# Attention weighed in four column quarters of the PE array: three key tiles and their GpSimd sum at once, in place of two key tiles with a ones column

## The chip, the cores and the metric

The kernel runs on one core of a Trainium2 chip. The metric is the device time of one execution in microseconds (us); lower is better. The core has the engines PE (TensorE), DVE (VectorE), ACT (ScalarE), POOL (GpSimd) and the queue engine SP.

## The reference

One layer over 2048 tokens of width 1024: an embedding with low-rank additions, a layer norm and causal attention with 32 heads of width 32, and then a feed-forward layer with routed low-rank additions. The change is in the attention:

```python
qkv = hidden_states @ w_attn + b_attn
q, k, v = jnp.split(qkv, 3, axis=-1)
...
scores = jnp.einsum('bqhd,bkhd->bhqk', q, k) * SCALE
...
scores = jnp.where(causal[None, None], scores + bias[None], -jnp.inf)
attn = jax.nn.softmax(scores, axis=-1)
out = jnp.einsum('bhqk,bkhd->bqhd', attn, v).reshape(B, S, HIDDEN)
```

The kernel treats the 2048 tokens as one sequence per head (one batch row), so each head has 16 query tiles and 16 key tiles of 128.

## The kernel before

Stages follow one another: embedding, the product for q, k and v, attention, the projection, the feed-forward layer. Everything here is about `phase_attention` (lines 613 to 994) and the plan that orders it, `HeadPlan` (line 534).

**Slots.** A head has 40 slots. A slot is one key tile of 128 keys against one group of 512 queries; the four groups come from the last (16 key tiles) to the first (4 key tiles), so 16 + 12 + 8 + 4. The last four key tiles of a group lie on the diagonal: of those only the columns from `masked_columns` on (0, 128, 256, 384) are worked. Per slot PE computes the scores into one of three PSUM buffers `p_t` (`key_scores`, L946, on the diagonal with a bf16 mask matmul, L949), ACT takes the exponential into one of 20 tiles `pt` (L846).

**Weighing.** `weigh` (L974) multiplies the exponentials with the values. `vs` holds per key tile 33 columns: a one and the head's 32 values, so that row 0 of the output is the sum of the exponentials. Even key tiles go to columns 0 to 32 of the array (PSUM partitions 0 to 32 of `p_o`), odd ones to columns 64 to 96; both run at the same time. Queries are cut into two pieces of 256. In the first group of queries a product with zeros (`none`, L964) opens the odd side. The matmuls are fp32; each stands in the trace as two records. The work is done in bursts of four slots, `LAG` = 8 slots later:

```python
return self.LAG + self.BATCH - 1 if (s + 1) % self.BATCH == 0 else None
```

**Output.** ACT copies the two halves of `p_o` to `ot` (L855, two copies), PE turns `ot` by four transposes into a score buffer (`turn_out`, L914), DVE adds the halves (L756), takes the reciprocal of the sum (L761) and multiplies (L767).

**Work for the next head.** Beside this, PE computes 40 score pieces of the next head (`score`, L899, mask L902) into one of three buffers `p_s`, shared with the outputs, and DVE takes their maximum (L750). For each half of the queries DVE then forms the rows of maxima (L785, L790, L795), PE turns them (`turn_rows`, L908), ACT copies (L863), and SP moves them by DMA into the query tile that the next head reads.

**What sets the order.** Each engine's program is written out, head by head and slot by slot: `AT` gives the slot in which each of the 40 pieces stands, `HeadPlan` places the turns three slots after the last piece of a half and the outputs twelve slots after the end of a group. Engines take their instructions in this order and wait on semaphores (`exp_done`, `pv_done`, `item_used`, `w_made`, ...). POOL does nothing in the attention but set a few tables at its start.

Of the kernel before, what the change touches and what calls it, by code (L numbers as in the profile page):

```python
# [6 lines left out]
F32 = mybir.dt.float32  # L7
# [6 lines left out]
P = 128  # L14
# [11 lines left out]
H = 32  # L26
HD = D // H
VC = HD + 1
ODD = 64
# [325 lines left out]
def phase_qkv(nc, a, xh, xl, ident):  # L355


    with ExitStack() as ctx:
# [12 lines left out]
        v_out = [sb(f"v_out{k}", [P, P // HD, TB, VC]) for k in range(2)]  # L371
# [19 lines left out]
        v_ones = sem("v_ones")  # L391
# [24 lines left out]
        def _(sp):  # L416
# [37 lines left out]
        def _(act):  # L454
# [5 lines left out]
            def results(i, b):  # L460
                for k in range(NB):
                    if b < 2:
                        act.wait_ge(y_biased, NB * (3 * i + b) + k + 1)
                        after(act, qk_stored[k], 32 * (2 * i + b))
                        act.activation(y_h[k][:], y[k % 2][:], ACT.Copy).then_inc(y_high, 1)
                    else:
                        act.wait_ge(vt_done, NB * i + k + 1)
                        after(act, v_stored[k % 2], 16 * (2 * i + k // 2))
                        turned = p_vt[k % 2][:].rearrange("p t (a d) -> p t a d", a=P // HD)
                        act.activation(v_out[k % 2][:, :, :, 1:VC].rearrange("p a t d -> p t a d"), turned, ACT.Copy).then_inc(v_full, 1)  # L470
# [3 lines left out]
        def _(dve):  # L474
            for k in range(2):
                dve.memset(v_out[k][:, :, :, 0:1], 1.0).then_inc(v_ones, 1)
# [54 lines left out]
class HeadPlan:  # L531
# [5 lines left out]
    BATCH = 4  # L537
    PIECE = 256
    RAW = 20
    HALVES = 2  # L540
    BUFS = 3
    AT = (0, 0, 1, 3, 4, 4, 6, 7, 9, 9, 10, 11, 12, 13, 13, 15, 15, 18, 18, 18,
          19, 21, 21, 22, 23, 23, 24, 24, 26, 27, 30, 30, 30, 31, 31, 34, 34, 35, 36, 36)

    def __init__(self):
# [20 lines left out]
        assert n % self.BATCH == 0 and self.LAG % self.BATCH == 0 and self.BATCH % 2 == 0  # L566
        assert all((x + 1) % self.BATCH == 0 for x in self.ends)

    def batch(self, s):

        return self.LAG + self.BATCH - 1 if (s + 1) % self.BATCH == 0 else None
# [39 lines left out]
def phase_attention(nc, a, o, ident):  # L611
# [11 lines left out]
    NI = len(plan.items)  # L623
# [5 lines left out]
    OR = ODD + VC  # L629
    HQ = NT // 2  # L630
    FAR_BELOW = -3.0e38
    with ExitStack() as ctx:  # L632
# [7 lines left out]
        vs = [sb(f"vs{b}", [P, NT, VC]) for b in range(3)]  # L640
# [27 lines left out]
        exp_done = sem("exp_done")  # L668
        pv_done = sem("pv_done")
# [18 lines left out]
        def _(sp):  # L688
# [26 lines left out]
            def period(h, b):  # L715
                if isinstance(h, int) and h == H - 1:
                    return
                if not (isinstance(h, int) and h + 2 >= H):

                    after_plainly(sp, passed, st_done, N * h)  # L720
                    after_plainly(sp, passed, pv_done, N * h)
# [6 lines left out]
        def _(pool):  # L728
# [5 lines left out]
            for k in range(2):  # L734
                step.link(pool.memset(ot[k][:], 0.0))
            step.link(pool.memset(none[:], 0.0))
            pool.sem_inc(tables_made, 1)

        @block.vector
        def _(dve):  # L740
# [11 lines left out]
            def output(x, n, d, buf):  # L752

                got = p_s[buf][:, 0:QG * OC].rearrange("p (q a d) -> p q d a", q=QG, a=2)[:, :, 0:VC, :]
# [3 lines left out]
            def share_of(h, x, d):  # L758

                dve.wait_ge(item_used, d + 1)  # L760
                dve.reciprocal(share[:], osum[:, :, 0]).then_inc(osum_made, 1)  # L761

            def share_out(h, x, d):

                g = plan.groups[x[1]]
                dve.wait_ge(osum_made, NG * h + x[1] + 1)
                dve.tensor_tensor(o[:, QG * g:QG * g + QG, bass.ds(h * HD, HD)], osum[:, :, 1:VC],  # L767
# [43 lines left out]
            def period(h, b):  # L811
                more = not (isinstance(h, int) and h == H - 1)
                items = plan.period(h)
                for s in range(N):
# [23 lines left out]
        def _(act):  # L838
            def exponentials(h, b, s):
# [3 lines left out]
                if exists(before[0]):  # L843
                    after(act, pv_done, N * before[0] + before[1] + 1)
# [20 lines left out]
            act.wait_ge(tables_made, 1)  # L865
# [21 lines left out]
        def _(pe):  # L887
# [22 lines left out]
            def turn_out(h, x, buf):  # L910
                u = x[1]
                after_plainly(pe, passed, ot_copied, 2 * (NG * h + u + 1))
# [39 lines left out]
            def weigh(h, b, at):  # L952
# [3 lines left out]
                u, g, _ = plan.slots[at]  # L956
                if at == 0:
                    pe.wait_ge(v_in[b], (h - b) * 16 + 48)
                if plan.slots[at][2] == 0:
                    after(pe, ot_copied, 2 * (NG * h + u - 1))  # L960
                after(pe, exp_done, N * h + at + plan.BATCH)
                for e in range(at, at + plan.BATCH, 2):
                    if plan.slots[e][2] == 0 and g == 0:
                        pe.matmul(p_o[u % 2][ODD:ODD + VC, 0:P], vs[b][:, 0, :], none[:], start=True, stop=False)  # L964
                    for p0 in range(0, HALF, plan.PIECE):
                        for s in (e, e + 1):
                            k = plan.slots[s][2]
                            c = masked_columns(g, k)
                            lo, hi = max(p0, c), p0 + plan.PIECE
                            if lo >= hi:  # L970
                                continue
                            first = k < 2 and lo == c and not (g == 0 and k == 1)
                            to = ODD * (k % 2)
                            last = pe.matmul(p_o[u % 2][to:to + VC, lo:hi], vs[b][:, k, :], pt[s % plan.RAW][:, lo:hi], start=first,  # L974
                                             stop=(k >= QG * g + QG - 2 and hi == HALF))
                            if hi == HALF:
                                last.then_inc(pv_done, 1)
# [16 lines left out]
            for s in range(N - plan.LAG, N, plan.BATCH):  # L994
                weigh(H - 1, (H - 1) % 3, s)
# [494 lines left out]
```

## Time and profile before

| | |
|---|---|
| median of 3 runs | 2486.81 us (2486.78 to 2489.68) |
| the profiled execution | 2484.03 us |
| its span, first to last instruction | 2482.3 us |
| PE busy | 2380.0 us (96%) |
| DVE busy | 1313.4 us (53%) |
| ACT busy | 947.4 us (38%) |
| POOL busy | 175.4 us (7%) |
| mean granted PE clock | 0.978 of full speed |

Busy time is the union of an engine's instructions over the span. A matmul's end is modelled and includes its way through the array, so neighbouring matmuls overlap; what a matmul costs is read from the start of one to the start of the next. The attention fills the span from about 700 to 2000 us.

### The profile page before, as it was taken

Reading aid. Unit: us, or ns where it says so; the run is one execution under the profiler, and the core shown is the slowest. Engines: PE = TensorE matmul, PEld = TensorE weight load, DVE = VectorE, ACT = ScalarE, POOL = GpSimd, SP = SyncE. Lnnn points to the kernel's source line nnn. Section 1 sums busy time; section 2 is a strip of 40 time slices with the busy share of each in tenths; the row PEclk is TensorE's granted clock in tenths of the full one; section 3 lists DMA queues with packets and bytes.
Section 4 is the critical chain, followed back from the end, with each engine's and each line's share of the span. In section 5 each row is a group of like instructions: output and inputs, shape, how many; then the busy total and the mean of one; then the engine's idle time right before and its main releaser. Section 6 shows DMA issues by size and latency. Waiting matters only on the chain. (4 is left out here: it accounts for less than half of the span.)

```text
span 2482.3 us, 37446 instructions
## 1 busy us (share of the span) xinstructions
PE 2380.0 (96%) x13888; PEld 1670.0 (67%) x13888; DVE 1313.4 (53%) x2720; ACT 947.4 (38%) x1888; POOL 175.4 (7%) x180
## 2 busy tenths in 40 slices
PE   6789999999969999999999999999999989979999
PEld 5668888888745565656566566556566568858887
DVE  6832222222256666666666666666666444454444
ACT  2211111111125665656555665656566630121110
POOL 5400000000000000000000000000000022211111
PEclk9989999999969999999999999999999989989999
DMA  5533232332351212222121213222121031130000
GB/s 165 175 124 103 93 94 87 105 106 89 93 104 32 62 32 62 48 46 62 32 62 32 62 32 62 47 47 60 34 62 32 2 111 42 51 103 34 34 34 34
DMA packets 70132, 166.81 MB, mean 67 GB/s; under 512 B 10460, under 2 KB 27868, under 8 KB 63708
## 3 DMA queue, kind: packets, MB, share of 16 engines
q1 hardware_dynamic: 62952, 140.82, 21.6%
q0 software_dynamic: 7040, 24.12, 3.3%
q8 instruction: 88, 1.44, 0.2%
q14 instruction: 52, 0.43, 0.1%
HBM read 105.11 MB, written 59.28 MB: 66 GB/s over the span
## 5 line engine op out<-in xcount | busy, mean ns | idle before, releaser
L750 DVE TENSOR_REDUCE top<-p_s 128x1 f32<-128x512 f32 (+3 forms) x1280 | 720.3, 606 | 348.6 <-PE p_s L902 281.3
L846 ACT ACTIVATE pt<-p_t 128x512 f32<-128x512 f32 (+3 forms) x1280 | 617.6, 534 | 495.9 <-PE p_t L946 285.6
L974 PE MATMUL p_o<-pt,vs 128*33 128x256 f32 (+1 forms) x4608 | 558.6, 371 | 0.0
L946 PE MATMUL p_t<-qs,ks 100*128 100x512 f32 (+3 forms) x1280 | 475.5, 413 | 1.4 <-DMA qs<-turned 0.6
L899 PE MATMUL p_s<-ks,qs 100*128 100x512 f32 (+3 forms) x1280 | 448.6, 405 | 20.5 <-DMA qs<-rows_scratch 20.5
L974 PEld LDWEIGHTS p_o<-pt,vs 128*33 128x33 f32 x4608 | 257.4, 110 | 211.8 <-issue 31.3
L946 PEld LDWEIGHTS p_t<-qs,ks 100*128 100x128 f32 x1280 | 239.9, 192 | 148.1 <-issue 103.5
L99 PE MATMUL p_y<-xh,wq_h 128*128 128x512 f32 x768 | 302.7, 394 | 9.9 <-DVE wq_l L484 9.9
L101 PE MATMUL p_y<-xh,wq_l 128*128 128x512 f32 x768 | 300.1, 391 | 0.0
L100 PE MATMUL p_y<-xl,wq_h 128*128 128x512 f32 x768 | 299.6, 390 | 0.0
L899 PEld LDWEIGHTS p_s<-ks,qs 100*128 100x128 f32 x1280 | 248.9, 198 | 48.1 <-issue 20.7
L497 DVE TENSOR_SCALAR y<-p_y,qkv_bias 128x512 f32<-128x512 f32 x96 | 71.8, 749 | 311.7 <-PE p_vt L510 195.4
L99 PEld LDWEIGHTS p_y<-xh,wq_h 128*128 128x128 f32 x768 | 144.8, 188 | 39.5 <-DVE wq_l L484 10.3
L101 PEld LDWEIGHTS p_y<-xh,wq_l 128*128 128x128 f32 x768 | 144.6, 188 | 30.7
L100 PEld LDWEIGHTS p_y<-xl,wq_h 128*128 128x128 f32 x768 | 144.8, 189 | 29.5
L855 ACT ACTIVATE ot<-p_o 33x512 f32<-33x512 f32 x256 | 149.8, 585 | 4.7 <-PE p_o L974 1.5
L470 ACT ACTIVATE v_out<-p_vt 128x512 f32<-128x512 f32 x32 | 19.3, 606 | 305.5 <-PE p_vt L510 302.9
L902 PE MATMUL p_s<-ident_b,mask_b 128*128 128x128 bf16 x512 | 118.9, 235 | 0.0
L949 PE MATMUL p_t<-mask_b,ident_b 128*128 128x128 bf16 x512 | 118.5, 231 | 0.0
L99 PE MATMUL p_f<-wf_h,x_h 128*128 128x512 f32 x256 | 104.8, 409 | 5.9 <-DVE wf_l L1326 5.9
L1076 POOL COPY o_now<-o 128x1024 f32 (+1 forms) x16 | 16.6, 1038 | 1317.4 <-POOLq L632 1311.5
L99 PE MATMUL p_e<-wp_h,a_h 128*128 128x512 f32 x256 | 102.7, 401 | 6.8 <-DVE a_l L1117 4.0
(151 smaller groups left out, 2355.4 us busy)
## 6 DMA issues: line engine op xcount, KB each, us to landing
qs<-qh_scratch SPq DMA_DIRECT2D x64, 256.0 KB
ks<-kh_scratch SPq DMA_DIRECT2D x64, 256.0 KB
wq_raw<-in_w_qkv POOLq DMA_DIRECT2D x24, 512.0 KB, 4.4
v_scratch<-v_out SPq DMA_DIRECT2D x32, 264.0 KB, 2.4
vs<-v_scratch SPq DMA_DIRECT2D x32, 264.0 KB
h_scratch<-w_row SPq DMA_DIRECT2D x16, 512.0 KB, 4.3
qh_scratch<-y_h SPq DMA_DIRECT2D x32, 256.0 KB, 2.7
ql_scratch<-y_l SPq DMA_DIRECT2D x32, 256.0 KB, 3.3
```

What stands on the lines that cost most here:

```text
L99: pe.matmul(out, ah, bh, start=start, stop=False)
L100: pe.matmul(out, ah, bl, start=False, stop=False)
L101: return pe.matmul(out, al, bh, start=False, stop=stop)
L497: dve.tensor_scalar(y[k % 2][:], p_y[k][:], bias[:, b, bass.ds(i, 1)], ATT_SCALE if b == 0 else 1.0, ALU.add, ALU.mult).then_inc(y_biased, 1)
L750: dve.tensor_reduce(top[:, t, c // CHUNK:c // CHUNK + 1], p_s[buf][:, 0:width], AX_X, ALU.max).then_inc(item_used, 1)
L846: act.activation(pt[s % plan.RAW][:, c:], p_t[(N * h + s) % plan.BUFS][:, c:], ACT.Exp).then_inc(exp_done, 1)
L855: act.activation(ot[u % 2][at:at + VC, :], p_o[u % 2][at:at + VC, :], ACT.Copy).then_inc(ot_copied, 1)
L899: last = pe.matmul(p_s[buf][:, c - c0:c - c0 + n], qs[b][0:KR, base:base + P], ks[b][0:KR, c:c + n], start=True, stop=(c + n <= base))
L902: last = pe.matmul(p_s[buf][:, base - c0:base - c0 + P], mask_b[:], ident_b[:], start=False, stop=True)
L946: last = pe.matmul(p_t[(N * h + s) % plan.BUFS][:, c:], ks[b][0:KR, k * P:(k + 1) * P], qs[b][0:KR, g * HALF + c:(g + 1) * HALF], start=Tr ...
L949: last = pe.matmul(p_t[(N * h + s) % plan.BUFS][:, c:c + P], ident_b[:], mask_b[:], start=False, stop=True)
L974: last = pe.matmul(p_o[u % 2][to:to + VC, lo:hi], vs[b][:, k, :], pt[s % plan.RAW][:, lo:hi], start=first, stop=(k >= QG * g + QG - 2 and ...
```

## The change

- The values lose their ones column: `vs`, `v_out` and the DRAM scratch have 32 columns per key tile.
- The 40 slots are cut into 15 **chunks** of three key tiles within a group (6, 4, 3 and 2 chunks; the last of a group has one, three, two and one tile). The three tiles go to column quarters 0, 1 and 2 of the array (partitions 0, 32 and 64 of `p_o`).
- The fourth quarter takes a product of a single ones column with the sum of the chunk's tiles. POOL makes that sum in one of five tiles `acc` (`gather`, two adds for three tiles); a chunk of one tile takes the tile itself.
- The bursts are named by `BURSTS`: eight of one chunk, three of two, eleven in all; each stands behind the score of the slot eight after its last tile. Before `weigh` PE waits for POOL's sum (`acc_made`).
- In the first group of queries two products with zeros (128 and 256 columns) open quarters 1 and 2.
- ACT copies `p_o` to `ot` in one piece of 97 partitions. DVE takes the reciprocal straight from the transposed sums in PSUM, and adds three parts in place of two.
- `AT` has other slots, so some pieces, one turn (29 in place of 27) and what stands around them move.
- In the q, k, v stage two memsets and a wait for the ones column go.

```diff
+    CHUNKED = 3
+    ACCS = 5
...
-    AT = (0, 0, 1, 3, 4, 4, 6, 7, 9, 9, 10, 11, 12, 13, 13, 15, 15, 18, 18, 18,
...
+    AT = (2, 2, 2, 3, 4, 4, 6, 7, 9, 9, 9, 11, 11, 12, 15, 15, 15, 16, 16, 18, 19, 21, 22, 22, 23, 23, 23, 26, 26, 26, 28, 29, 31, 32, 32, 34, 34, 36, 36, 36)
+    BURSTS = ((0,), (1,), (2,), (3,), (4, 5), (6,), (7,), (8, 9), (10,), (11, 12), (13, 14))
...
+        for burst in self.BURSTS:
+            at = self.chunks[burst[-1]][-1] + self.LAG
+            self.beside[at % n] = (at // n, burst)
...
+            def gather(h, i):
...
+                to = acc[(NC * h + i) % plan.ACCS]
+                after(pool, pv_done, NC * h + i - plan.ACCS + 1)
+                pool.wait_ge(exp_done, N * h + slots[1] + 1)
+                if cols[0] < cols[1]:
+                    pool.tensor_copy(to[:, cols[0]:cols[1]], tiles[0][:, cols[0]:cols[1]])
+                two = pool.tensor_tensor(to[:, cols[1]:], tiles[0][:, cols[1]:], tiles[1][:, cols[1]:], ALU.add)
+                if plan.whole[i]:
+                    two.then_inc(acc_step, 1)
+                    pool.wait_ge(acc_step, sum(plan.whole) * h + sum(plan.whole[:i + 1]))
+                    pool.wait_ge(exp_done, N * h + slots[2] + 1)
+                    pool.tensor_tensor(to[:, cols[2]:], to[:, cols[2]:], tiles[2][:, cols[2]:], ALU.add).then_inc(acc_made, 1)
...
-                dve.tensor_reduce(osum[:], got, AX_X, ALU.add).then_inc(item_used, 1)
...
-                dve.reciprocal(share[:], osum[:, :, 0]).then_inc(osum_made, 1)
...
+                dve.reciprocal(share[:], got[:, :, SUM]).then_inc(osum_made, 1)
+                dve.tensor_reduce(osum[:], got[:, :, 0:SUM].rearrange("p q (a d) -> p q d a", a=3), AX_X, ALU.add).then_inc(item_used, 1)
...
-                for at in (0, ODD):
-                    act.activation(ot[u % 2][at:at + VC, :], p_o[u % 2][at:at + VC, :], ACT.Copy).then_inc(ot_copied, 1)
+                act.activation(ot[u % 2][:], p_o[u % 2][0:OR, :], ACT.Copy).then_inc(ot_copied, 1)
...
+                if plan.summed[i]:
+                    pe.wait_ge(acc_made, sum(plan.summed) * h + sum(plan.summed[:i + 1]))
+                    total = acc[(NC * h + i) % plan.ACCS]
+                else:
+                    total = pt[slots[0] % plan.RAW]
+                for p0 in range(0, HALF, plan.PIECE):
+                    hi = p0 + plan.PIECE
+                    for j, s in enumerate(slots):
+                        c = masked_columns(g, plan.slots[s][2])
+                        if max(p0, c) < hi:
+                            pe.matmul(p_o[u % 2][HD * j:HD * j + HD, max(p0, c):hi], vs[b][:, plan.slots[s][2], :],
+                                      pt[s % plan.RAW][:, max(p0, c):hi], start=(opens and p0 == c == 0),
+                                      stop=(hi == HALF and plan.last_in(i, j)))
+                    c = masked_columns(g, k0)
+                    if max(p0, c) < hi:
+                        last = pe.matmul(p_o[u % 2][SUM:SUM + 1, max(p0, c):hi], ones[:], total[:, max(p0, c):hi],
+                                         start=(opens and p0 == 0), stop=(hi == HALF and plan.last_in(i, 0)))
+                last.then_inc(pv_done, 1)
...
-                    if plan.batch(s) is not None:
-                        hh, at = back(h, s, plan.batch(s), N)
-                        weigh(hh, b if hh == h else (b + 2) % 3, at)
                     key_scores(h, b, s)
+                    if s in plan.beside:
+                        late, burst = plan.beside[s]
+                        for i in burst:
+                            weigh(h - late, (b - late) % 3, i)
```

How the programs of two engines read before and after, at three places. First PE, in slots 7 to 11 of a head, where the first key tiles of the longest group are weighed; `p_t` are the scores of a slot, `p_s` pieces of the next head or outputs, `p_o` the weighing. Before:

```order
L946 MATMUL p_t<-qs,ks 128x512 x2
L899 MATMUL p_s<-ks,qs 128x512 x2
L946 MATMUL p_t<-qs,ks 128x512
L899 MATMUL p_s<-ks,qs 128x512
L974 MATMUL p_o<-pt,vs 33x256 x8
L946 MATMUL p_t<-qs,ks 128x512
L899 MATMUL p_s<-ks,qs 128x256
L902 MATMUL p_s<-ident_b,mask_b 128x128
L914 MATMUL p_s<-ident,ot 128x97 x4
```

Now:

```order
L975 MATMUL p_t<-qs,ks 128x512 x2
L928 MATMUL p_s<-ks,qs 128x512 x3
L975 MATMUL p_t<-qs,ks 128x512
L1006 MATMUL p_o<-pt,vs 32x256 x3
L1011 MATMUL p_o<-acc,ones 1x256
L1006 MATMUL p_o<-pt,vs 32x256 x3
L1011 MATMUL p_o<-acc,ones 1x256
L975 MATMUL p_t<-qs,ks 128x512
L928 MATMUL p_s<-ks,qs 128x256
L931 MATMUL p_s<-ident_b,mask_b 128x128
```

Eight matmuls for four key tiles (four pairs) became eight for three key tiles and their sum (two fours), one slot earlier and behind that slot's score.

Second DVE, around the first half's rows of maxima and the output of the longest group (slots 26 to 29; `peak` and `w_hl` are the maxima and their negatives, `share` and `osum` the output). Before:

```order
L750 TENSOR_REDUCE top<-p_s 128x1 x16
L785 TENSOR_REDUCE peak<-top 128x8
L790 TENSOR_SCALAR w_hl<-peak 128x8
L795 SCALAR_TENSOR_TENSOR w_hl<-peak,w_hl 128x8
L750 TENSOR_REDUCE top<-p_s 128x1 x2
L756 TENSOR_REDUCE osum<-p_s 128x132
L761 RECIPROCAL share<-osum 128x4
L767 TENSOR_TENSOR o<-osum,share 128x4x32
```

Now:

```order
L786 TENSOR_REDUCE top<-p_s 128x1 x17
L818 TENSOR_REDUCE peak<-top 128x8
L792 RECIPROCAL share<-p_s 128x4
L793 TENSOR_REDUCE osum<-p_s 128x128
L823 TENSOR_SCALAR w_hl<-peak 128x8
L800 TENSOR_TENSOR o<-osum,share 128x4x32
L828 SCALAR_TENSOR_TENSOR w_hl<-peak,w_hl 128x8
```

The second instruction on `w_hl`, for which PE's turn waits, stood ahead of the output; now it stands behind the whole of it.

Third PE, at that turn (L908 before, L937 now, `p_s<-ident,w_hl`). Before:

```order
L974 MATMUL p_o<-pt,vs 33x256 x8
L946 MATMUL p_t<-qs,ks 128x128
L949 MATMUL p_t<-mask_b,ident_b 128x128
L899 MATMUL p_s<-ks,qs 128x512
L902 MATMUL p_s<-ident_b,mask_b 128x128
L908 MATMUL p_s<-ident,w_hl 16x128
L914 MATMUL p_s<-ident,ot 128x97 x4
L946 MATMUL p_t<-qs,ks 128x512 x3
```

Now:

```order
L943 MATMUL p_s<-ident,ot 128x97 x4
L975 MATMUL p_t<-qs,ks 128x512
L928 MATMUL p_s<-ks,qs 128x512
L975 MATMUL p_t<-qs,ks 128x512
L1006 MATMUL p_o<-pt,vs 32x256 x3
L1011 MATMUL p_o<-acc,ones 1x256
L1006 MATMUL p_o<-pt,vs 32x256 x3
L1011 MATMUL p_o<-acc,ones 1x256
L928 MATMUL p_s<-ks,qs 128x384
L931 MATMUL p_s<-ident_b,mask_b 128x128
L937 MATMUL p_s<-ident,w_hl 16x128
```

The output's transposes stood right behind the turn; now they stand ahead of it, with two slots' scores, two pieces and a burst in between.

## Rows read from the trace of the kernel before

**Rows 1.** Stretches: from:to, length, PE, PEld, DVE, ACT, POOL busy us, PEclk, DMA

```profile
1300.00:1500.00 200.00, 200.00 (x1383) 120.06 (x1384) 133.21 (x292) 120.31 (x252) 0.00 (x0) 1.00 0.23 48
```

**Rows 2.** Groups by shape, PE, 690 to 1930 us: busy, mean ns, idle before

```profile
L899 PE MATMUL p_s<-ks,qs 100*128 100x512 f32 x877 | 354.8, 440 | 20.5 <-DMA qs<-rows_scratch 20.5
...
L914 PE MATMUL p_s<-ident,ot 97*128 97x97 f32 x476 | 59.6, 248 | 0.0
...
L908 PE MATMUL p_s<-ident,w_hl 128*16 128x128 f32 x62 | 17.1, 277 | 1.1 <-DVE w_hl L795 1.1
```

**Rows 3.** Timeline, PE, bursts of 16 and of 12 records: start us, us

```profile
1308.03 1.92 PE L974 MATMUL p_o<-pt,vs 128*33 128x256 f32 x16
1309.88 0.33 PE L946 MATMUL p_t<-qs,ks 100*128 100x128 f32 x1
...
1324.11 1.48 PE L974 MATMUL p_o<-pt,vs 128*33 128x256 f32 x12
1325.53 0.50 PE L946 MATMUL p_t<-qs,ks 100*128 100x512 f32 x1
1325.87 0.39 PE L899 MATMUL p_s<-ks,qs 100*128 100x512 f32 x1
```

**Rows 4.** Timeline, PE, the zeros of two neighbouring heads and plain scores

```profile
1327.70 0.30 PE L964 MATMUL p_o<-none,vs 128*33 128x128 f32 x1
...
1367.07 0.39 PE L946 MATMUL p_t<-qs,ks 100*128 100x512 f32 x1
1367.29 0.39 PE L899 MATMUL p_s<-ks,qs 100*128 100x512 f32 x1
1367.61 0.30 PE L964 MATMUL p_o<-none,vs 128*33 128x128 f32 x1
```

**Rows 5.** Groups by shape, POOL, whole span

```profile
L1279 POOL TENSOR_TENSOR rest<-o,f_bias 128x1024 f32<-128x1024 f32 x16 | 45.2, 2828 | 198.1 <-DVE out L1369 189.2 <-DMA f_bias<-in_b_base 9.0
L1086 POOL TENSOR_TENSOR h_in<-h_in,p_bias 128x1024 f32<-128x1024 f32 x16 | 38.7, 2417 | 125.5 <-DMA h_in<-h_scratch 125.5
...
L1076 POOL COPY o_now<-o 128x1024 f32 x12 | 12.5, 1038 | 0.0
...
L1275 POOL COPY norm_now<-norm 128x2 f32<-128x2 f32 x4 | 0.7, 182 | 20.0 <-POOLq L1021 20.0
```

**Rows 6.** Timeline, DVE and POOL, feed-forward stage

```profile
2247.15 0.80 DVE L1316 TENSOR_SCALAR xn<-o,norm_now 128x1024 f32<-128x1024 f32 x1
...
2247.42 2.80 POOL L1279 TENSOR_TENSOR rest<-o,f_bias 128x1024 f32<-128x1024 f32 x1 [25.65 <-DVE out L1369]
...
2248.31 0.31 DVE L1345 TENSOR_TENSOR z<-p_z,z_half 128x144 f32<-128x144 f32 x1
...
2248.65 1.60 DVE L1347 TENSOR_TENSOR logit<-z,r_bias 128x15 f32<-128x15 f32 x1
```

**Rows 7.** One line, L1347: times, duration ns min/median/max, first and last start

```profile
L1347 DVE TENSOR_TENSOR logit<-z,r_bias x16: 174/1601/1700, 2234.0 to 2466.0; 128x15 f32<-128x15 f32 x16
```

**Rows 8.** Groups by shape, DVE, 690 to 1930 us

```profile
L750 DVE TENSOR_REDUCE top<-p_s 128x1 f32<-128x512 f32 x875 | 564.2, 684 | 126.6 <-PE p_s L902 63.2 <-PE p_s L899 61.3
L750 DVE TENSOR_REDUCE top<-p_s 128x1 f32<-128x384 f32 x125 | 69.4, 555 | 72.9 <-PE p_s L902 72.3
...
L756 DVE TENSOR_REDUCE osum<-p_s 128x132 f32<-128x264 f32 x119 | 50.9, 428 | 66.2 <-PE p_s L914 65.8 <-issue 0.4
...
L767 DVE TENSOR_TENSOR o<-osum,share 128x128 f32<-128x128 f32 x118 | 34.4, 292 | 4.1
L761 DVE RECIPROCAL share<-osum 128x4 f32<-128x4 f32 x119 | 21.2, 178 | 4.1
L790 DVE TENSOR_SCALAR w_hl<-peak 128x8 fp32r<-128x8 f32 x62 | 10.6, 172 | 2.1
L795 DVE SCALAR_TENSOR_TENSOR w_hl<-peak,w_hl 128x8 fp32r<-128x8 f32 x62 | 10.4, 168 | 2.1
```

**Rows 9.** Groups by shape, ACT, 690 to 1930 us

```profile
L855 ACT ACTIVATE ot<-p_o 33x512 f32<-33x512 f32 x240 | 140.4, 585 | 3.0
```

More of the change, by code:

```diff
@@ L27 @@
 HD = D // H
-VC = HD + 1
-ODD = 64
+SUM = 3 * HD
 QG = 4
@@ L565, in __init__, with last_in @@
         assert max(t for t, _ in self.items) < n
[L566 to L571, printed above, removed]
+        self.chunks = []
+        for u in range(NG):
+            own = [i for i, x in enumerate(self.slots) if x[0] == u]
+            self.chunks += [own[i:i + self.CHUNKED] for i in range(0, len(own), self.CHUNKED)]
+        self.chunk_of = {s: i for i, x in enumerate(self.chunks) for s in x}
+        self.summed = [len(x) > 1 for x in self.chunks]
+        self.whole = [len(x) == self.CHUNKED for x in self.chunks]
+        assert [i for x in self.BURSTS for i in x] == list(range(len(self.chunks)))
+        self.beside = {}
+        for burst in self.BURSTS:
+            at = self.chunks[burst[-1]][-1] + self.LAG
+            self.beside[at % n] = (at // n, burst)
+    def last_in(self, i, j):
+        u = self.slots[self.chunks[i][0]][0]
+        return not any(len(x) > j and self.slots[x[0]][0] == u for x in self.chunks[i + 1:])
     def pieces(self, u):
@@ L733, in _, with period @@
                                          pattern=[[1, P]], channel_multiplier=-1))
-            for k in range(2):
-                step.link(pool.memset(ot[k][:], 0.0))
+            step.link(pool.memset(ones[:], 1.0))
             step.link(pool.memset(none[:], 0.0))
             pool.sem_inc(tables_made, 1)
+            def gather(h, i):
+                slots = plan.chunks[i]
+                cols = [masked_columns(*plan.slots[s][1:]) for s in slots]
+                tiles = [pt[s % plan.RAW] for s in slots]
+                to = acc[(NC * h + i) % plan.ACCS]
[10 more added lines that the diff above has]
+                else:
+                    two.then_inc(acc_made, 1)
+            def period(h, _):
+                for i in range(NC):
+                    if plan.summed[i]:
+                        gather(h, i)
+            heads(pool, period)
         @block.vector
@@ L950, in key_scores, with weigh @@
                 last.then_inc(st_done, 1)
-            def weigh(h, b, at):
+            def weigh(h, b, i):
                 if not exists(h):
                     return
-                u, g, _ = plan.slots[at]
-                if at == 0:
+                slots = plan.chunks[i]
+                u, g, k0 = plan.slots[slots[0]]
+                opens = k0 == 0
+                if slots[0] == 0:
                     pe.wait_ge(v_in[b], (h - b) * 16 + 48)
[L959 to L977, printed above, removed]
@@ new lines, in weigh @@
+                if opens:
+                    after(pe, ot_copied, NG * h + u - 1)
+                pe.wait_ge(exp_done, N * h + slots[-1] + 1)
+                if opens and g == 0:
+                    for j in (1, 2):
+                        pe.matmul(p_o[u % 2][HD * j:HD * j + HD, 0:j * P], vs[b][:, 0, :], none[:, 0:j * P], start=True, stop=False)
+                if plan.summed[i]:
+                    pe.wait_ge(acc_made, sum(plan.summed) * h + sum(plan.summed[:i + 1]))
+                    total = acc[(NC * h + i) % plan.ACCS]
+                else:
+                    total = pt[slots[0] % plan.RAW]
@@ L993, in _ @@
             heads(pe, period)
-            for s in range(N - plan.LAG, N, plan.BATCH):
-                weigh(H - 1, (H - 1) % 3, s)
+            for s in sorted(plan.beside):
+                if plan.beside[s][0]:
+                    for i in plan.beside[s][1]:
+                        weigh(H - 1, (H - 1) % 3, i)
             for i, (x, n, d) in enumerate(tail(plan)):
```

46 lines of the change are left out of this document (20 added, 26 removed).

## The prediction

> **What bounds the kernel now.** I looked first at the stretches: in the attention PE is busy 200 of 200 us at a granted clock of 1.00 (the 2.4 GHz level), with DVE at 133 (67%), ACT at 120 (60%) and POOL at nothing [rows 1]. A busy PE can hide waits, so I read the idle columns of its groups next: over 31 heads the pieces lose 20.5 us to DMAs, the turns 1.1 us to DVE and the output's transposes nothing [rows 2]. PE therefore waits for nobody; a head costs the sum of its matmuls' distances. The zeros of neighbouring heads start at 1327.70 and 1367.61: a head lasts **39.91 us** [rows 4]. Whatever PE sheds here is gained, until another engine is late.
>
> **Streaming.** A burst of 16 records lasts from 1308.03 to the next score at 1309.88, so 1.85 us; one of 12 lasts 1.42 [rows 3]. A matmul is two records, which I call passes. The long burst has 8 passes of 256 columns on the even side, the short one 6 there and on the odd side 2 of 256 and 4 of 128. The difference is 0.43 for two passes: **0.215 us per pass of 256**, and 1.85 - 8 x 0.215 = 0.13 fixed. The short burst fits its even side (6 x 0.215 + 0.13 = 1.42), not the columns of both sides (they would give 0.63 of the long burst's 1.72, so 1.21), so the two sides run independently, each at its own pace. Before, a head's busier side has 6 bursts of 8 passes and 4 of 6: 72. Now the busiest quarter has 5 x 4 + 1 = 21 passes in the longest group (the last chunk is half a width, one pass's worth), 12 + 3 = 15 in the next, 8 + 2 = 10, and 4 + 1 = 5: 51. If four quarters run as freely as two sides, 21 passes go: **-4.52 us** a head. The zeros for quarters 1 and 2 fit beside quarter 0.
>
> **The eleventh burst.** Its fixed 0.13, and its edges: a score in front of a burst takes 0.32 (1367.29 to 1367.61), not the 0.22 of 1367.07 to 1367.29 [rows 4], and the first score behind one 0.34 (1325.53 to 1325.87) [rows 3]. Together **+0.34**. PE alone would need 39.91 - 4.52 + 0.34 = 35.73 us a head.
>
> **POOL's sums.** No row shows an add of 512 columns. The nearest, L1086 with 1024, has a mean of 2.417 us [rows 5]: in proportion 1.21; with the 0.18 of a two-column copy as its fixed part [rows 5], 1.30. I take 1.24. A head has 25 adds, 17 of 512 columns, 10,880 columns in all, and four copies of 128: 26 to 29 us by these ends, I say **27**, against 35.7. A chunk's two adds end some 2.5 us behind the second exponential; the burst stands 8 slots (7 us) behind the last. So PE's wait for `acc_made` costs nothing while POOL keeps up; without this cover everything on PE's queue would wait, scores too.
>
> **DVE against POOL.** This is the new wait. In the feed-forward stage L1347, an addition of 15 columns with both inputs in SBUF, starts at 2248.65 under POOL's add and ends at 2250.25, just behind that add (2250.22) [rows 6]; over 16 executions it takes 0.17 at best, 1.60 at the median [rows 7]. L1345, with one input in PSUM, passes under the same add in 0.31 [rows 6]. In the other direction the POOL add L1279, begun inside DVE's L1316, takes 2.80 [rows 6], 0.4 above L1086. So a DVE instruction with two SBUF inputs stands still until POOL's add is done. In the attention that is L767 (4 a head) and L795 (2 a head) [rows 8]; the maxima L750 read PSUM. POOL adds 27 of some 37 us, so a hit waits half of 1.24 in the mean: 0.45 each, 2.7 us of DVE a head.
>
> The Trainium skill, SBUF — State Buffer, "Who interferes with whom", makes the pair of ports that both engines share an exclusive lock, held for the whole instruction, and counts a `tensor_scalar` in a two-port mode among its takers as well. By that the two L790-type instructions a head wait too, 0.9 us more of DVE; the trace does not show one under a POOL add.
>
> Where does PE feel it? At the first half's turn. The second `w_hl` instruction now stands behind the output of the longest group, so the chain from that output's transposes to the turn is 0.25 (L914) [rows 2] + 0.18 (L761) + 0.56 (384 elements, as the L750 row of 384) + 0.17 (L790) + 0.29 (L767) + 0.17 (L795) [rows 8] + some 0.15 of steps = 1.77 us, with two instructions that POOL can hold. PE has between the two 3 scores x 0.22, a burst of 4 passes and its edges (0.86 + 0.34) and a piece of 384 columns with its mask (some 0.25, an estimate from the plain 0.22): 2.1 us. Free of POOL, the turn is on time; with both held for 1.24, 2.15 us late. I take 0.75 each, above the mean since the chunks are full there: **+1.2** a head. The second half's turn has no output in front of it, and slack: 0.
>
> **Pieces.** `AT` now bunches three pieces in six slots and up to five in two neighbours. DVE (26.6 us a head [rows 1], +0.5 for four wider sums, +2.7) then works 30 of 37 us, and a piece of 0.22 on PE needs 0.6 on DVE, with three buffers. Before, bunches of three cost nothing [rows 2]; six waits of one L750 each (0.68 [rows 8], less its own 0.22) would be 2.8. I take **+0.5**, nearer the row that shows nothing.
>
> **Without effect.** ACT loses four copies of 0.585 [rows 9], 2.3 us of 24 a head, off the path. The memsets, the narrower values and SP's loads (two heads ahead) are covered by a busy PE; without that cover they are parts of a microsecond each.
>
> **Sum.** 39.91 - 4.52 + 0.34 + 1.2 + 0.5 = 37.43, so 2.48 us a head, 79 us in 32. The profiled execution, 2484.03, becomes 2405; the median stands 2.8 above it: **2408 us**.
>
> **Rivals.**
> - *Nothing waits.* POOL's adds fall between the six DVE instructions, and the bunches cost nothing. For it: today's zero waits. Against it: L1347's median. 4.18 x 32 = 134: 2353.
> - *Three at once is not three times.* The quarters start one after another and share feeds, so that a pass takes longer. Two sides show nothing of the kind. A pass a quarter of the way from the free 0.215 to the 0.43 of two pairs in turn, 0.27, gives 51 x 0.27 = 13.8 for 15.5, +0.34: 1.4 a head, with waits half hidden 0.7: 2464. The Trainium skill, TensorE: Matmul & The Clock Gate, "Measured speedup vs the span model", has 2.38 times for three column tiles; by that a pass would be 0.215 x 3 / 2.38 = 0.27.
> - *POOL becomes the bound.* An add takes 0.4 longer, as L1279 against L1086 [rows 5]: 37 us a head, DVE held longer too: 38.5 to 39.5, 2442 to 2474. It turns slower only from 0.5 more on each of 25 adds.
> - *Slower: four quarters run as two pairs.* Place: every burst. A pass of the four then takes 0.43: 51 x 0.43 = 21.9 for 15.5, +0.34, so +6.8 a head: 2705. It decides from 0.30 per pass on, where 51 passes cost what 72 did. For it: the trace shows no more than two sides at once. Against it: those two don't disturb each other.
> - *Slower: DVE loses the pair twice.* POOL's next add starts before the waiting DVE does: 1.24 more for each of six, 7.4 of DVE a head, the turn 2.5 later and pieces behind it: 40 to 42, 2490 to 2550. L1347 can't tell: POOL had one add there.
>
> **Numbers.** Forecast 0.48, nothing waits 0.19, a slower pass 0.08, POOL's bound 0.12, pairs 0.06, the pair lost twice 0.07. A measurement of this kernel can tell about 0.2% (5 us) from no change. Faster takes the first three and most of the fourth, 0.84; slower the last two, 0.13; same 0.03. From 2352 (nothing waits, at its end) to 2465 (a slower pass, most of POOL's bound) about 2 in 10 is left out.
>
> **What would show it.** Passes of L1006 and L1011 in fours at 0.215; bursts of eight matmuls at 0.99; a head of 37.4 us. L937 idle for L828 near 1.2 a head; L800 and L828 above 0.29 and 0.17, up to 1.5; POOL near 27 us a head; no idle on `acc`. The prediction is wrong if bursts are longer than 1.1 us, if PE waits for L765, or if L937 waits for nothing.

## The result, and the profile after

The changed kernel takes **2360.2 us** (median of three, 2359.83 to 2360.45) against 2486.81 before: a ratio of 0.9487, 95% interval 0.9466 to 0.9509. The forecast was 2408 in a range of 2352 to 2465; the time lies inside it, near its lower end, close to the rival in which nothing waits (2353). The direction is right, and 79 of the 127 us gained were forecast; what is not right in the working are its two terms for waits, the turn and the pieces.

The profiled execution took 2359.83 us with a span of 2358.1, 124.2 less than the one before. In this text a head's length in a run is the distance from the first exponential of its third head to that of its 29th, over 26. Before it is 39.93, now **35.96 us**. 32 x 3.97 = 127, so the whole difference is in the attention.

First the stretch of [rows 1] (from:to, length, busy us of PE, PEld, DVE, ACT, POOL, granted clock, DMA), then groups of PE by shape from 690 to 1800 us (busy, mean ns | idle before them), which answer to [rows 2]:

```profile
1300.00:1500.00 200.00, 199.99 (x1845) 121.62 (x1845) 151.03 (x321) 122.44 (x256) 158.67 (x159) 1.00 0.28 58
```

```profile
L1006 PE MATMUL p_o<-pt,vs 128*32 128x256 f32 x3808 | 378.4, 385 | 0.0
L1011 PE MATMUL p_o<-acc,ones 128*1 128x256 f32 x1426 | 365.3, 378 | 0.0
L928 PE MATMUL p_s<-ks,qs 100*128 100x512 f32 x868 | 338.0, 444 | 20.2 <-DMA qs<-rows_scratch 20.0 <-DVE osum L793 0.2
...
L937 PE MATMUL p_s<-ident,w_hl 128*16 128x128 f32 x61 | 16.9, 277 | 1.1 <-DVE w_hl L828 1.1
```

PE is as full as before at the same granted clock of 1.00. The bursts wait for neither ACT nor POOL, and the turn (L937) has the same 1.1 us in all as L908 had, in both kernels a single wait, before 800 us. That is the first sign of the miss: the prediction wanted 1.2 us here in every head. POOL now works 158.67 of 200 us, or 28.5 of a head's 35.96.

The timeline of PE around that turn (start us, us, engine, line, operation) answers to [rows 3] as well:

```profile
1108.46 0.50 PE L943 MATMUL p_s<-ident,ot 97*128 97x97 f32 x4
...
1109.62 0.42 PE L1006 MATMUL p_o<-pt,vs 128*32 128x256 f32 x3
1109.64 0.59 PE L1011 MATMUL p_o<-acc,ones 128*1 128x256 f32 x2
1109.86 0.39 PE L1006 MATMUL p_o<-pt,vs 128*32 128x256 f32 x3
...
1110.29 0.39 PE L1006 MATMUL p_o<-pt,vs 128*32 128x256 f32 x3
1110.61 0.44 PE L928 MATMUL p_s<-ks,qs 100*128 100x384 f32 x1
1110.90 0.23 PE L931 MATMUL p_s<-ident_b,mask_b 128*128 128x128 bf16 x1
1110.97 0.27 PE L937 MATMUL p_s<-ident,w_hl 128*16 128x128 f32 x1
```

Three matmul records of the tiles and the one of the sums start within 0.02 us, and the next such four 0.21 to 0.24 later: the four quarters run side by side, each pass at the 0.215 of before. The burst lasts from 1109.62 to the score at 1110.61: 0.99 us, as predicted. The turn follows the mask piece without a gap.

Now the two engines that can hold each other up, in the same place: DVE's and POOL's timelines, and then their groups by shape, 690 to 1800 us ([rows 5 to 8] of before).

```profile
1109.56 0.53 DVE L793 TENSOR_REDUCE osum<-p_s 128x128 f32<-128x384 f32 x1
1110.00 0.16 DVE L823 TENSOR_SCALAR w_hl<-peak 128x8 fp32r<-128x8 f32 x1
1110.12 0.29 DVE L800 TENSOR_TENSOR o<-osum,share 128x128 f32<-128x128 f32 x1
1110.33 0.16 DVE L828 SCALAR_TENSOR_TENSOR w_hl<-peak,w_hl 128x8 fp32r<-128x8 f32 x1
```

```profile
1108.38 0.29 POOL L759 COPY acc<-pt 128x128 f32<-128x128 f32 x1
1108.63 0.74 POOL L760 TENSOR_TENSOR acc<-pt 128x256 f32<-128x256 f32 x1
1109.45 0.46 POOL L765 TENSOR_TENSOR acc<-acc,pt 128x128 f32<-128x128 f32 x1
1110.55 1.28 POOL L760 TENSOR_TENSOR acc<-pt 128x512 f32<-128x512 f32 x1 [0.65 <-ACT pt L877]
```

```profile
L800 DVE TENSOR_TENSOR o<-osum,share 128x128 f32<-128x128 f32 x117 | 55.5, 475 | 3.0
L828 DVE SCALAR_TENSOR_TENSOR w_hl<-peak,w_hl 128x8 fp32r<-128x8 f32 x61 | 10.8, 178 | 1.1
L823 DVE TENSOR_SCALAR w_hl<-peak 128x8 fp32r<-128x8 f32 x61 | 10.2, 167 | 1.1
```

```profile
L760 POOL TENSOR_TENSOR acc<-pt 128x512 f32<-128x512 f32 x270 | 346.6, 1284 | 172.0 <-ACT pt L877 170.9 <-PE p_o L1011 0.9
L765 POOL TENSOR_TENSOR acc<-acc,pt 128x512 f32<-128x512 f32 x240 | 307.4, 1281 | 30.7 <-ACT pt L877 14.3
```

The two instructions that I expected POOL to hold, L800 and L828, stand at 1110.12 and 1110.33. POOL's last add before them ended at 1109.91 (1109.45 + 0.46), the next begins at 1110.55: they fall into POOL's idle time, in this and in every head. The three POOL instructions ahead of the gap show why it idles there. They belong to the chunk of slots 25 to 27, which lies on the diagonal, so its copy and adds have 128, 256 and 128 columns and not 512. L828 takes 0.16 at this turn; at the second half's turn it stands under a POOL add and takes 0.20. Of the four L800 of a head two are free (0.29) and two are held, with means of 0.68 and 0.64, and each of them in all of the 27 heads from the third on. One of the held, DVE and then POOL:

```profile
1127.44 0.66 DVE L800 TENSOR_TENSOR o<-osum,share 128x128 f32<-128x128 f32 x1
```

```profile
1126.66 1.29 POOL L760 TENSOR_TENSOR acc<-pt 128x512 f32<-128x512 f32 x1
```

So DVE does lose time to POOL's adds, about 0.8 us a head; the first experiment shows what PE loses by it.

### The profile page after: what moved, and what is told of

Its sections match the earlier page's. It is cut to its first block and busy times, and to the rows that moved or that the text cites. A ratio compares the mean times of both kernels' runs of the same rounds, so it can differ in the third digit from the quotient of the medians.

```text
span 2358.1 us, 43052 instructions
## 1 busy us (share of the span) xinstructions
PE 2254.8 (96%) x15680; PEld 1607.7 (68%) x15680; DVE 1324.4 (56%) x2718; ACT 880.9 (37%) x1760; POOL 1090.4 (46%) x1107
## 5 line engine op out<-in xcount | busy, mean ns | idle before, releaser
L786 DVE TENSOR_REDUCE top<-p_s 128x1 f32<-128x512 f32 (+3 forms) x1280 | 713.5, 605 | 258.8 <-PE p_s L931 164.5
L760 POOL TENSOR_TENSOR acc<-pt 128x512 f32<-128x512 f32 (+3 forms) x416 | 472.2, 1135 | 177.3 <-ACT pt L877 176.2
L928 PE MATMUL p_s<-ks,qs 100*128 100x512 f32 (+3 forms) x1280 | 450.4, 417 | 20.2 <-DMA qs<-rows_scratch 20.0
L975 PE MATMUL p_t<-qs,ks 100*128 100x512 f32 (+3 forms) x1280 | 462.3, 405 | 1.5 <-ACT pt L877 1.1
L765 POOL TENSOR_TENSOR acc<-acc,pt 128x512 f32<-128x512 f32 (+3 forms) x384 | 421.7, 1098 | 42.7 <-ACT pt L877 15.1
L1006 PE MATMUL p_o<-pt,vs 128*32 128x256 f32 (+1 forms) x4608 | 421.4, 373 | 1.4 <-POOL acc L765 1.4
L1011 PE MATMUL p_o<-acc,ones 128*1 128x256 f32 (+1 forms) x1600 | 395.2, 374 | 0.0
L928 PEld LDWEIGHTS p_s<-ks,qs 100*128 100x128 f32 x1280 | 240.5, 197 | 128.4 <-issue 57.9
L1006 PEld LDWEIGHTS p_o<-pt,vs 128*32 128x32 f32 x4608 | 186.1, 109 | 79.7 <-issue 35.4
L446 POOL DMA_DIRECT2D wq_raw<-in_w_qkv x24 | 12.7, 532 | 447.4 <-DVE wq_l L479 429.3
L1011 PEld LDWEIGHTS p_o<-acc,ones 128*1 128x1 f32 x1600 | 104.7, 82 | 61.7
L1318 POOL TENSOR_TENSOR rest<-o,f_bias 128x1024 f32<-128x1024 f32 x16 | 45.2, 2825 | 197.0 <-DVE out L1408 188.0
```

What stands on the lines that cost most here:

```text
L760: two = pool.tensor_tensor(to[:, cols[1]:], tiles[0][:, cols[1]:], tiles[1][:, cols[1]:], ALU.add)
L765: pool.tensor_tensor(to[:, cols[2]:], to[:, cols[2]:], tiles[2][:, cols[2]:], ALU.add).then_inc(acc_made, 1)
L786: dve.tensor_reduce(top[:, t, c // CHUNK:c // CHUNK + 1], p_s[buf][:, 0:width], AX_X, ALU.max).then_inc(item_used, 1)
L928: last = pe.matmul(p_s[buf][:, c - c0:c - c0 + n], qs[b][0:KR, base:base + P], ks[b][0:KR, c:c + n], start=True, stop=(c + n <= base))
L975: last = pe.matmul(p_t[(N * h + s) % plan.BUFS][:, c:], ks[b][0:KR, k * P:(k + 1) * P], qs[b][0:KR, g * HALF + c:(g + 1) * HALF], start=Tr ...
L1006: pe.matmul(p_o[u % 2][HD * j:HD * j + HD, max(p0, c):hi], vs[b][:, plan.slots[s][2], :], pt[s % plan.RAW][:, max(p0, c):hi], start=(opens ...
```

## Experiments

Each time is a median in rounds beside the kernel before, which took 2486 to 2488 us there; the ratio is to that, with its 95% interval.

**POOL's sums left out.** The fourth quarter reads a constant tile, `flat`, that is filled once.

```
-  if plan.summed[i]:
-      pe.wait_ge(acc_made, sum(plan.summed) * h + sum(plan.summed[:i + 1]))
-      total = acc[(NC * h + i) % plan.ACCS]
-  else:
-      total = pt[slots[0] % plan.RAW]
+  total = flat if plan.summed[i] else pt[slots[0] % plan.RAW]
...
-  heads(pool, period)
```

> Leaves out POOL's sums: the fourth quarter reads a constant tile, so the denominators are not those of the reference. My theory (PE's distances are the whole head, POOL and its hold on DVE cost PE nothing): 2354 to 2361 us, at most 0.2 us a head less than the changed kernel's 2360. Rival (POOL's sums cost the 1.7 us a head that the prediction gave them, and something else gained more): about 2305 us.

Measured: 2356.42 (2356.12 to 2358.17), ratio 0.9472 [0.9456, 0.9488]; head 35.88.

```profile
1300.00:1500.00 200.00, 200.00 (x1841) 122.58 (x1840) 146.42 (x322) 122.47 (x257) 0.00 (x0) 1.00 0.28 58
```

POOL's sums cost 4 us of 2360, 0.08 a head. DVE loses 4.6 us in 200 to them (151.03 against 146.42), about 0.8 a head where I had 2.7. The turn itself doesn't change: with no POOL add in the attention it starts 0.07 behind the mask piece, as in the changed kernel (L932 and L938 here are L931 and L937 there).

```profile
1328.12 0.23 PE L932 MATMUL p_s<-ident_b,mask_b 128*128 128x128 bf16 x1
1328.19 0.27 PE L938 MATMUL p_s<-ident,w_hl 128*16 128x128 f32 x1
```

**The fourth quarter left almost empty.**

```
-  if max(p0, c) < hi:
-      last = pe.matmul(p_o[..][SUM:SUM + 1, ..], ones[:], total[..], ..)
+  if opens and max(p0, c) < hi:
+      last = pe.matmul(p_o[..][SUM:SUM + 1, ..], ones[:], flat[..], ..)
```

> Leaves out the fourth quarter's matmul in all but the first chunk of each group, where it reads a constant tile; POOL still makes its sums and PE still waits for them. My theory (four quarters run as freely as two sides): the same time, 2355 to 2364 us. Rival (quarters share a feed, a pass of four is slower than one of three): 2340 us or less, bursts of three shorter than 0.95 us.

Measured: 2361.91 (2361.26 to 2363.74), ratio 0.9497 [0.9481, 0.9513]; head 35.97. The records of PE in the stretch of 200 us fall from 1845 to 1626 and the time stays: the fourth stream of matmuls is hidden behind the other three.

**More bursts: every chunk alone (15 a head for 11).**

```
-  BURSTS = ((0,), (1,), (2,), (3,), (4, 5), (6,), (7,), (8, 9), (10,), (11, 12), (13, 14))
+  BURSTS = ((0,), (1,), (2,), (3,), (4,), (5,), (6,), (7,), (8,), (9,), (10,), (11,), (12,), (13,), (14,))
```

> Same computation, fifteen bursts a head, every chunk alone. My theory (0.34 us a burst): four more, 1.36 us a head, 44 us: 2404 us. Rival (the gain comes from bursts so short that scores flow evenly, and edges cost little): 2360 us or less.

Measured: 2402.85 (2401.69 to 2403.56), ratio 0.9657 [0.9641, 0.9673]; head 37.33. 1.37 a head for four bursts: **0.34 us each**, the price in the prediction. (The changed kernel's eleven bursts are seven of one chunk and four of two, as `BURSTS` has them; the list of the change counts them as eight and three.)

**Fewer bursts: nearly all in pairs (8).**

```
+  BURSTS = ((0, 1), (2, 3), (4, 5), (6, 7), (8, 9), (10,), (11, 12), (13, 14))
```

> Same computation, eight bursts a head in place of eleven (two chunks in most). My theory (a burst's own price is 0.34 us, nothing else waits): three bursts less, 1.0 us a head, 33 us: 2327 us. Rival (bursts of 1.85 us leave DVE or ACT without work and PE pays it back behind them): 2345 to 2365 us, with idle on L928 or L975.

Measured: 2384.51 (2383.09 to 2386.75), ratio 0.9585 [0.9569, 0.9601]; head 36.79. It is slower than the changed kernel, where the price alone would have made it faster, and slower than the rival's range too. PE's timeline, then DVE's and POOL's, in one of the places:

```profile
1319.22 0.63 PE L975 MATMUL p_t<-qs,ks 100*128 100x512 f32 x2
1320.20 0.38 PE L928 MATMUL p_s<-ks,qs 100*128 100x256 f32 x1 [0.35 <-DVE top L786]
```

```profile
1318.30 0.53 DVE L793 TENSOR_REDUCE osum<-p_s 128x128 f32<-128x384 f32 x1
1318.86 0.69 DVE L800 TENSOR_TENSOR o<-osum,share 128x128 f32<-128x128 f32 x1
1319.47 1.27 DVE L786 TENSOR_REDUCE top<-p_s 128x1 f32<-128x512 f32 x2
```

```profile
1318.10 1.30 POOL L760 TENSOR_TENSOR acc<-pt 128x512 f32<-128x512 f32 x1
```

The piece at 1320.20 needs one of the three p_s buffers, which DVE's maxima (L786) had not yet freed; and DVE was late because an output stood ahead of them, whose L800 was held to the end of POOL's add (0.69 for 0.29). Pieces, bursts and outputs now meet where the table of slots had not foreseen them. The idle time of L928 for L786 comes to 9.9 us in 29 heads, 0.34 of the 1.85 a head that are missing against the price; for the rest this place is an example, not a proof.

**The two tables by themselves.** First the changed kernel with the table of slots of before, then the kernel before with the new table; nothing else differs.

```
-  AT = (2, 2, 2, 3, 4, 4, 6, 7, 9, 9, 9, 11, ...)
+  AT = (0, 0, 1, 3, 4, 4, 6, 7, 9, 9, 10, 11, ...)
```

> The changed kernel with the slots of the kernel before for the pieces of the next head (AT). My theory (PE is bound by its matmuls, the order of the pieces matters little): 2355 to 2372 us. Rival (the new order of pieces carries a part of the gain): 2380 us or more, with PE idle for DVE.

Measured: 2404.55 (2404.37 to 2405.1), ratio 0.9664 [0.9648, 0.968]; head 37.39. The forecast from my theory (2355 to 2372) missed; the rival holds. Two rows of its PE groups, 690 to 1800 us (its lines stand one lower):

```profile
L929 PE MATMUL p_s<-ks,qs 100*128 100x512 f32 (+3 forms) x1195 | 449.8, 427 | 26.6 <-DMA qs<-rows_scratch 20.2 <-DVE top L787 5.5
...
L944 PE MATMUL p_s<-ident,ot 97*128 97x97 f32 x452 | 58.2, 251 | 7.0 <-DVE top L787 7.0
```

Pieces and the output's transposes wait for L787 to free a p_s buffer, which in the changed kernel's PE rows they do for 0.0. These rows show 12.5 us of some 41 in 29 heads. A modelled end can cover a wait: the weight loads of the two groups, which PE issues ahead of the matmuls, wait 77.4 us for L787, and 48.9 in the changed kernel. So the buffers are a part of the loss, and how much of it is not shown.

> The kernel before with the changed kernel's slots for the pieces (AT), its weighing untouched. My theory: 2482 to 2492 us, no change, since PE waited for nobody. Rival (the new order gains by itself): 2475 us or less.

Measured: 2517.42 (2516.17 to 2518.6), ratio 1.0117 [1.01, 1.0134]; head 40.91, so 1.2% slower than before, and outside what I expected. Here the turn is what waits in PE's rows, 9.6 us where [rows 2] had 1.1:

```profile
L907 PE MATMUL p_s<-ident,w_hl 128*16 128x128 f32 x54 | 14.9, 276 | 9.6 <-DVE w_hl L794 9.6
```

By the starts, the first half's turn stands 0.56 behind the mask piece ahead of it in each of 26 heads, where it had stood 0.07: half of the 0.97 a head that this run loses. Where the other half lies is open. So the new table is no gain of its own. Each table fits one weighing and costs about 1 to 1.4 us a head under the other.

**POOL made to add at the turn.** The chunk of slots 25 to 27 is summed at full width, which puts 512-column adds where POOL idled.

```
-  cols = [masked_columns(*plan.slots[s][1:]) for s in slots]
+  cols = [masked_columns(*plan.slots[s][1:]) if i != 9 else 0 for s in slots]
```

> POOL adds the chunk of slots 25 to 27 at its full width (three instructions of 0.29, 0.74 and 0.46 become two of 1.28; the added columns are read by nobody), so that it is adding while DVE runs L800 and L828 ahead of the first half's turn. My theory (POOL's add holds both, and the turn is on time only because POOL stands idle there): L800 and L828 held, L937 late by 0.3 to 0.6 us a head, 2370 to 2380 us. Rival (DVE's slack hides it, or small operands are not held): 2357 to 2363 us.

Measured: 2412.22 (2407.9 to 2417.31), ratio 0.9698 [0.968, 0.9716]; head 37.57. That lies outside both ranges. It is close to the 2408 of my forecast for the changed kernel, and by a wait at the same turn; the closeness is luck, since this wait is larger than the 1.2 of the forecast and the 0.5 for the pieces is absent. DVE, POOL and PE at one turn:

```profile
1312.26 1.05 DVE L823 TENSOR_SCALAR w_hl<-peak 128x8 fp32r<-128x8 f32 x1
1313.23 0.28 DVE L800 TENSOR_TENSOR o<-osum,share 128x128 f32<-128x128 f32 x1
1313.43 1.22 DVE L828 SCALAR_TENSOR_TENSOR w_hl<-peak,w_hl 128x8 fp32r<-128x8 f32 x1
```

```profile
1312.01 1.28 POOL L765 TENSOR_TENSOR acc<-acc,pt 128x512 f32<-128x512 f32 x1
1313.25 1.38 POOL L760 TENSOR_TENSOR acc<-pt 128x512 f32<-128x512 f32 x1
```

```profile
1313.16 0.23 PE L931 MATMUL p_s<-ident_b,mask_b 128*128 128x128 bf16 x1
1314.80 0.27 PE L937 MATMUL p_s<-ident,w_hl 128*16 128x128 f32 x1 [1.41 <-DVE w_hl L828]
```

L823 stands until 1313.31, when POOL's first add is done (1312.01 + 1.28 = 1313.29). L800 gets through in 0.28 and POOL's next add takes 0.10 longer for it; then that add holds L828 until 1314.65 (it ends itself at 1314.63). The two holds are 0.89 and 1.06, together 1.95. In the changed kernel L828 ends at 1110.49 and the turn comes at 1110.97, a slack of 0.48; 1.95 - 0.48 = 1.47, and 1.41 is shown. Over the whole run L937 waits 44.4 us for L828, 1.4 in each of 32 heads; the head is 1.61 longer. I had expected L800 and L828 to be held, and 0.3 to 0.6 a head; held were L823 and L828, each nearly a whole add.

**POOL nearly full.** Each full chunk also gets a copy of 512 columns that nobody reads.

```
+  if plan.whole[i]:
+      pool.tensor_copy(spare[:], tiles[0][:])
```

> POOL makes one more copy of 512 columns in each of the twelve chunks of three (about 0.55 us each, 6.6 us a head, to a spare tile), so that it has 35.7 us of work in a head of 35.94. My theory (POOL has 6.8 us a head of room, some of it in places where it can't be used): PE waits for the sums, a head of 36.5 to 38 us, 2378 to 2425 us. Rival (its work is hidden however long, as it starts eight slots early): 2357 to 2365 us.

Measured: 2375.83 (2374.44 to 2377.57), ratio 0.9547 [0.9531, 0.9563]; head 36.21.

```profile
1300.00:1500.00 200.00, 199.49 (x1850) 122.10 (x1848) 151.56 (x323) 122.01 (x256) 194.37 (x227) 1.00 0.26 54
```

The time lies between my theory's range and the rival's. POOL works 97% of the time, PE still doesn't wait for a sum, and it costs 0.25 a head, nearly all of it at the turns: the first half's starts 0.28 behind the mask piece in the mean of 26 heads, where the changed kernel has 0.07. L831 (the L828 of this kernel) rises to a mean of 0.356, and at this turn it takes from 0.25 to 0.57, by head. The cover of eight slots is long enough for a POOL that is nearly full.

**Bursts and slots chosen together.** The eight bursts of above with another table, nine bursts with a third, and eight cut elsewhere with a fourth:

```
+  AT = (0, 1, 1, 3, 4, 4, 5, 7, 7, 9, 10, 13, 13, 14, 15, 17, 17, 18, 18, 19, 20, 21, 21, 22,
+        23, 23, 24, 26, 26, 28, 28, 30, 31, 31, 32, 34, 34, 35, 35, 35)
```

```
+  AT = (0, 1, 2, 4, 4, 6, 6, 7, 8, 9, 11, 11, 14, 14, 15, 16, 16, 17, 17, 18, 19, 20, 21, 22,
+        23, 23, 23, 26, 26, 27, 28, 30, 30, 31, 33, 34, 34, 35, 35, 35)
+  BURSTS = ((0,), (1, 2), (3,), (4, 5), (6, 7), (8, 9), (10,), (11, 12), (13, 14))
```

```
+  AT = (0, 1, 1, 3, 3, 5, 5, 7, 7, 9, 10, 13, 13, 14, 15, 16, 16, 17, 18, 18, 19, 20, 21, 22,
+        23, 23, 23, 26, 26, 27, 28, 30, 31, 31, 32, 33, 34, 35, 35, 36)
+  BURSTS = ((0, 1), (2,), (3,), (4, 5), (6, 7), (8, 9), (10, 11, 12), (13, 14))
```

> The eight bursts of the run with all chunks but one in pairs (its head was 36.77 us, of which some 2 us were waits of TensorE for the p_s buffers), with the pieces moved to other slots, so that none stands close behind a long burst. Theory: a burst has a fixed price of 0.34 us of TensorE (1.42 in 4 bursts fewer), and the loss of that run was pieces that stood in the wrong slots for it. Then 3 bursts fewer than the changed kernel with no new wait: 3 x 0.34 = 1.02 a head, 33 us in 32 heads, about 2328 us, at least below 2345. Rival: a burst of 1.85 us starves VectorE and then makes a queue of pieces wherever they stand; then 2355 to 2385 as before the move.

> Nine bursts a head (the chunks in pairs, but the first, the fourth and the eleventh alone), with a table of slots of its own. Theory (0.34 us a burst, waits only by the place of the pieces): 2 x 0.34 = 0.68 a head, 22 us, about 2338 us. Rival (long bursts starve VectorE wherever the pieces stand): 2355 to 2380.

> Eight bursts a head, cut elsewhere: chunks 0 and 1 together, 2 and 3 alone, then pairs, but 10 to 12 in one burst of three; a table of slots of its own. Theory (0.34 us a burst, waits only by the place of the pieces): 3 x 0.34 = 1.02 a head, 33 us, about 2328 us. Rival (long bursts starve VectorE wherever the pieces stand): 2355 to 2385; the burst of three, some 2.3 us long, would show it first.

Measured: eight in pairs 2355.85 (2354.5 to 2357.58), ratio 0.9472 [0.9457, 0.9488], head 35.78; **nine 2334.9** (2332.76 to 2335.47), ratio 0.9388 [0.9373, 0.9404], head 35.13; eight cut elsewhere 2350.91 (2348.38 to 2352.94), ratio 0.9457 [0.9441, 0.9473], head 35.71. The weight loads of the pieces, 690 to 1800 us, with what their idle time waited for (it is a sign of late buffers, not time that PE lost); the changed kernel, eight in pairs before and after its pieces were moved, nine bursts, and eight cut elsewhere:

```profile
L928 PEld LDWEIGHTS p_s<-ks,qs 100*128 100x128 f32 x1240 | 233.1, 197 | 125.1 <-issue 56.7 <-DVE top L786 43.3 <-DVE osum L793 10.0
```

```profile
L928 PEld LDWEIGHTS p_s<-ks,qs 100*128 100x128 f32 x1213 | 232.9, 197 | 152.4 <-DVE top L786 83.1 <-issue 44.0 <-DVE osum L793 10.0
```

```profile
L928 PEld LDWEIGHTS p_s<-ks,qs 100*128 100x128 f32 x1243 | 243.7, 197 | 143.0 <-DVE top L786 55.7 <-issue 51.7 <-DVE osum L793 19.6
```

```profile
L928 PEld LDWEIGHTS p_s<-ks,qs 100*128 100x128 f32 x1267 | 243.2, 197 | 101.6 <-issue 52.3 <-DVE top L786 32.8 <-DVE osum L793 0.3
```

```profile
L928 PEld LDWEIGHTS p_s<-ks,qs 100*128 100x128 f32 x1247 | 243.1, 198 | 129.5 <-issue 81.0 <-DVE top L786 26.2 <-DVE osum L793 8.2
```

Nine bursts do what the price says (2338 expected) and a little more, 0.84 a head for two bursts fewer and a table of their own, and this version beats both kernels; its interval lies wholly below that of the changed kernel. Moving the pieces gave the eight bursts 29 us, but 28 and 23 us of the expected gain are missing in the two versions with eight: the first lies at the rival's edge, the second in neither range. In the eight in pairs 75 of 93 us of waiting for DVE are still there after the move (osum's share doubled), against 53 in the changed kernel. The last row has only 34, so waiting of the pieces for DVE doesn't account for its 23 us. One table was tried for each cut, so whether a better one exists or long bursts starve DVE wherever the pieces stand is open. (The first forecast's "1.42 in 4 bursts fewer" is the 1.37 above, for four bursts more; the price stays 0.34.)

## Why the prediction was nearly right, and where it failed

- **Streaming, -4.52 a head: right.** The burst of eight matmuls takes the 0.99 us that was forecast, and the fourth quarter is free. The slower pass of the rival (0.27) would have made it 1.21, two pairs in turn 1.85. The Trainium skill, TensorE: Matmul & The Clock Gate, "Measured speedup vs the span model", has 2.38 times for three column tiles. This trace doesn't agree: three tiles and a sum go together at 0.215 a pass, as two sides did, and not at the 0.27 of that rival.
- **The eleventh burst, +0.34: right**; 0.34 per burst with four more of them. The two terms together say 35.73 for PE alone; 35.96 were measured.
- **The turn, +1.2: the step that failed.** It read: "I take 0.75 each, above the mean since the chunks are full there". They are not: the chunk of which POOL is busy just before is a diagonal one, and POOL idles 0.65 us exactly where L800 and L828 stand. The measured term is 0: the turn stands where it stands without any POOL add. That POOL's add can hold this chain was right, as the run with that chunk at full width shows: it costs 1.6 a head when POOL does add there, more than I gave it. What was wrong is to treat a hit as chance, half an add at POOL's share of the time. The order of the work repeats, and in the changed kernel L800 and L828 are free at this turn in all 27 heads, as two other L800 are held in all 27. That is no law: with POOL nearly full the hold on L831 at this turn changes from head to head. The prediction had named the sign itself: L937 waiting for nothing.
- **Which instructions are held.** I counted on two SBUF inputs and left the one-input L823 out, as the trace of before had none under a POOL add. It is held too: 1.05 us for 0.17, to the end of the add. The sentence from the Trainium skill, SBUF — State Buffer, "Who interferes with whom", that counts `tensor_scalar` in a two-port mode among the takers of the shared pair, agrees with this row. The rival in which DVE loses the pair twice also has a grain of truth: after its turn with L800, DVE loses it to POOL's next add. It didn't come about in the changed kernel, and where it does, a head takes 37.6 us, not the 40 to 42 of that rival.
- **Pieces, +0.5: over-sized, and for the wrong reason.** What is left above PE's sum is 0.23 in all, 0.08 of it POOL's. I had charged the new table for its bunches. It is the old table that would have cost 1.4 a head under the new bursts. DVE's load was too high as well: 27 us a head for a forecast of 30, mostly since POOL holds it for about 0.8 and not 2.7.
- **POOL, 27 us a head: 28.5.** The add of 512 columns takes 1.28 us, not 1.24, inside the bounds of 1.21 and 1.30. It stays covered, even at 97% of the time.
- **Without effect: right.** ACT falls to 22.0 us a head (122.44 of 200), 2.0 less, and nothing shows it.

The sum without the two wrong terms is 35.73 a head, the rival "nothing waits", at 0.19; 7 us above it is where the kernel runs. That the time lies in the range is owed to this rival, which set its lower end, and not to the forecast's own sum. The rival's reason holds only in part: POOL's adds do fall on two L800 of each head, but not where PE feels it.

## What to carry to other kernels

Where two engines contend and the order repeats, don't price a wait at one place by an average: put the two engines' instructions side by side at the place that the path goes through, with the sizes that stand there (masked ones above all), and see whether they overlap. A table that places work between bursts belongs to the cut of the bursts: price one without the other and the sign can come out wrong; tune both together, which gave another 25 us here. Streams that use separate columns of the array could be priced here by the longest one alone, plus a fixed price per burst.

## What the runs showed of the hardware that I had not expected

- Four column quarters at once, three with 32 columns and one with a single column, cost no pass anything: 0.215 us for 256 columns, as with two sides.
- A one-input TENSOR_SCALAR of 8 columns waits for a POOL add to its end (1.05 us for 0.17 in the run with the full chunk), while the TENSOR_REDUCE L818, which in the same heads begins and ends under a POOL add, keeps a mean of 0.176.
- At the turn of the run with the full chunk DVE gets one instruction (L800, 0.28) through between two POOL adds, and the second add is 0.10 longer (1.38 for 1.28).
